# Softmax sums of a Perceiver layer inverted as columns, a new job order per head group, and the stage's end merged into the first MLP round

### What does this kernel compute?

```python
h = jnp.concatenate([x, latents], axis=1)
q = (latents @ q_w + q_b).reshape(b, k_len, NH, DH)
kv = (h @ kv_w + kv_b).reshape(b, p + k_len, NH, DH, 2)
kmat, v = (kv[..., 0], kv[..., 1])
attn = jnp.einsum('bkhd,bnhd->bhkn', q, kmat) / DH
attn = jnp.where(full_mask[:, None, None, :], attn, -jnp.inf)
attn = jax.nn.softmax(attn.astype(jnp.float32), axis=-1).astype(q.dtype)
attn_out = jnp.einsum('bhkn,bnhd->bkhd', attn, v).reshape(b, k_len, H)
attn_out = attn_out @ out_w + out_b + residual
out = rmsnorm(attn_out, postnorm_w)
out = jax.nn.gelu(out @ mlp_w1 + mlp_b1) @ mlp_w2 + mlp_b2
return out + residual
```

### What does the change do?

The context product of a head now puts the high part's block, the ones and the low part's block so that ScalarE copies 64 rows (sums and low product) at once into `cps`. A new job `r` transposes a group's copies (four transposes of 128x128), after which the sums are columns: VectorE inverts 128x8 values, spreads each over 32 elements, and a new job `b` turns them back with two transposes; VectorE then multiplies the group's sum straight from the PSUM bank. The low part of half of the values moves from GpSimd to VectorE. The job order in a group is new (`k` after the last `c`, `o`, `r` and `b` between others), and the last group's `c`, `r`, `b` and `o` are walked inside the first MLP round. The mask's row comes from another place, and GpSimd adds a row (the output bias) in that round which VectorE added before. What other hunks change are homes of these jobs and places in memory.

```diff
-    plan = [("q", 0, 0), ("k", 0, 0), ("v", 0, 0), ("y", 0, 0), ("v", 0, 1), ("y", 0, 1), ("s", 0, 0), ("q", 0, 1),
-            ("s", 0, 1), ("k", 0, 1), ("s", 0, 2), ("s", 0, 3), ("m", 0, 0)]
+    plan = [("q", 0, 0), ("k", 0, 0), ("v", 0, 0), ("y", 0, 0), ("q", 0, 1), ("s", 0, 0), ("v", 0, 1), ("y", 0, 1),
+            ("s", 0, 1), ("s", 0, 2), ("s", 0, 3), ("m", 0, 0), ("k", 0, 1)]
     for g in range(groups):
         u, i = divmod(g, 2)
         h, last = 4 * i, g == groups - 1
-        plan += [("e", u, h)]
+        out = [("o", u - 1, i)] if u else []
+        tail = each("L", 0) if last else [()] * 4
         if g:
             plan += [("c", u, 3) if i else ("c", u - 1, 7)]
         if u and not i:
-            plan += [("y", u, 0), ("y", u, 1), ("x", u - 1, 1)]
-        if last:
-            plan += [("e", u, h + 1), ("o", u - 1, i), ("x", u, 0), ("c", u, h), ("e", u, h + 2)] + TAIL[:2] + [
-                ("c", u, h + 1), ("e", u, h + 3)] + TAIL[2:] + [("c", u, h + 2)]
-            continue
-        plan += [("e", u, h + 1)]
+            plan += [("y", u, 0), ("e", u, h), ("y", u, 1)]
+        else:
+            plan += [("e", u, h)]
         if u < UNITS - 1:
             plan += [("v", u + 1, i)]
-        plan += score(g + 1, 0) + [("c", u, h)]
-        plan += [("e", u, h + 2)] + score(g + 1, 1) + [("c", u, h + 1)] + score(g + 1, 2)
-        if u:
-            plan += [("o", u - 1, i)]
-        if i:
-            plan += [("x", u, 0)]
-        plan += [("e", u, h + 3)] + score(g + 1, 3) + follow(g + 2, "q") + follow(g + 1, "m") + follow(g + 2, "k")
-        plan += [("c", u, h + 2)]
-    u = UNITS - 1
-    return plan + [("c", u, 7), ("x", u, 1), ("o", u, 0), ("o", u, 1)]
-
-
-TAIL = each("L", 0)
+        plan += [tail[0], ("e", u, h + 1)] + of(g - 1, "r") + score(g + 1, 0)
+        plan += (out if last else []) + [("c", u, h)] + score(g + 1, 1) + [tail[1], ("e", u, h + 2)]
+        plan += ([] if i else of(g - 1, "b")) + score(g + 1, 2) + (out if i and not last else [])
+        plan += [("c", u, h + 1)] + score(g + 1, 3) + [tail[2], ("e", u, h + 3), tail[3]]
+        plan += of(g + 2, "q") + of(g + 1, "m") + ([] if i else out) + (of(g - 1, "b") if i else [])
+        plan += [("c", u, h + 2)] + of(g + 2, "k")
+    return [e for e in plan if e]
+
+
 L1_PLAN = l1_plan()
-L1_JOBS = [e for e in L1_PLAN if e[0] not in "seyx"]
+L1_JOBS = [e for e in L1_PLAN if e[0] not in "sey"]
 L1_QK = [e for e in L1_PLAN if e[0] in "qk"]
+TURN_U = UNITS - 1
+MLP_TURN = ([F0[0], ("c", TURN_U, 7), ("r", TURN_U, 1), ("b", TURN_U, 1), F0[1], ("o", TURN_U, 0), ("o", TURN_U, 1)] +
+            F0[2:] + G0[:2] + each("L", 1) + G0[2:] + F1 + G1J)
...
-        while at + n < len(self.order) and self.order[at + n][0] in "OGov":
+        while at + n < len(self.order) and self.order[at + n][0] in "OGovrb":
...
-        put(1, Seg("mlp_in", MLP_IN, h, n, phase=4))
+        put(1, Seg("mlp_in", MLP_TURN, h, n, phase=4))
...
-        rcp = gel[:, 1, :].rearrange("p (s n) -> p s n", s=2)
-        cpart = sb("cpart", [P, 2, SEQ])
+        cps = sb("cps", [P, 2, SEQ])
+        rinv = sb("rinv", [P, 8])
+        spread = gel[:, 1, 0:2 * P].rearrange("p (f n) -> p f n", n=32)
-        lv = arena[:, 2 * PW + 2 * CW:LQK]
+        LV = 2 * PW + 2 * CW + VPAD
+        lvt = arena[:, LV:LQK].rearrange("p (t w) -> p t w", t=4)
...
+                if kind == "y" and i == 0:
+                    pool.wait_ge(vh_done, group + 1)
+                    g.tensor_tensor(v_part(0, True), v_raw(0), f32(v_part(0, False)), ALU.subtract).then_inc(vl_pool, 1)
+                if kind == "b":
+                    pool.wait_ge(ch_done, group + 1)
+                    g.tensor_tensor(lc[1][:, i, :], csum[:, i, :], f32(lc[0][:, i, :]), ALU.subtract).then_inc(cl_done, 1)
...
-                    if kind == "x":
-                        act.wait_ge(sum_done, group + 1)
-                        a_.activation(lc[0][:, i, :], csum[:, i, :], ACT.Copy).then_inc(ch_done, 1)
...
-                        row = 32 if i % 2 == 0 else 64
-                        hi_of(s, None, e, cpart[0:32, i % 2, :], src=ring[s.bank(e)][row:row + 32, 0:SEQ])
...
+                if kind == "b":
+                    act.wait_ge(ring_free, place(h, e) + 5)
+                    a_.activation(lc[0][:, i, :], csum[:, i, :], ACT.Copy).then_inc(ch_done, 1)
...
+                    if k >= 4:
+                        same = k - k % 4 - (3 if k % 4 < 2 else 1)
+                        act.wait_ge(ring_free, place(h, ("c", same // G1, same % G1)) + 5)
+                    if k >= 4:
+                        g = k // 4 - 1
+                        act.wait_ge(ring_full, place(h, ("r", g // 2, g % 2)) + 1)
+                    base, out = 64 - 64 * (i % 2), 64 * (i % 2)
+                    act.wait_ge(ring_full, at.job(e) + 1)
+                    a_.activation(cps[out:out + 64, i % 4 // 2, :], ring[at.bank(e)][base:base + 64, 0:SEQ],
+                                  ACT.Copy).then_inc(hi_done, 1 + at.outputs_after(e))
...
-                    if kind == "x":
-                        dve.wait_ge(ring_free, s.job(("c", u, 4 * i + 3)) + 5)
-                        v_.tensor_tensor(csum[:, i, :], csum[:, i, :], rcp[:, i, :], ALU.mult).then_inc(sum_done, 1)
...
-                    if kind == "c":
-                        if i % 4 == 0:
-                            dve.wait_ge(cl_done, s.h * 2 * UNITS + 2 * u + i // 4 - 2 + 3)
-                        r, top, sums = 32 * (i % 4), 32 * (i % 2), 64 - 64 * (i % 2)
-                        dve.wait_ge(ring_full, s.job(e) + 1)
-                        v_.reciprocal(rcp[r:r + 32, i // 4, :], bank[sums:sums + 32, 0:SEQ])
-                        dve.wait_ge(hi_done, s.job(e) + 1)
-                        v_.tensor_tensor(csum[r:r + 32, i // 4, :], bank[top:top + 32, 0:SEQ], cpart[0:32, i % 2, :],
-                                         ALU.add).then_inc(ring_free, 1)
...
+                if kind == "y" and i == 1:
+                    dve.wait_ge(vh_done, group + 1)
+                    v_.tensor_tensor(v_part(1, True), v_raw(1), f32(v_part(1, False)), ALU.subtract).then_inc(vl_dve, 1)
...
+                    if i % 4 == 0:
+                        dve.wait_ge(cl_done, h * 2 * UNITS + 2 * u + i // 4 + 1)
+                    r, top, low = 32 * (i % 4), 32 + 32 * (i % 2), 96 * (i % 2)
+                    dve.wait_ge(hi_done, at.job(e) + 1)
+                    v_.tensor_tensor(csum[r:r + 32, i // 4, :], bank[top:top + 32, 0:SEQ],
+                                     cps[low:low + 32, i % 4 // 2, :], ALU.add).then_inc(ring_free, 1)
...
+                if kind == "r":
+                    dve.wait_ge(ring_full, at.job(e) + 1)
+                    v_.reciprocal(rinv[:, :].rearrange("p (q s r) -> p s q r", q=2, s=2),
+                                  bank[:, :].rearrange("p (s q n) -> p s q n", s=2, q=2)[:, :, :, 32:65:32]
+                                  ).then_inc(ring_free, 1)
+                    dve.wait_ge(ring_free, at.job(e) + 5)
+                    v_.tensor_copy(spread, rinv[:, :].unsqueeze(2).broadcast_to([P, 8, 32])).then_inc(spread_done, 1)
+                if kind == "b":
+                    dve.wait_ge(ring_full, at.job(e) + 1)
+                    v_.tensor_tensor(csum[:, i, :], bank[:, 0:SEQ], csum[:, i, :], ALU.mult).then_inc(ring_free, 1)
...
-                        at = i // 2 * 160 + i % 2 * 64
...
-                                ins = t_.matmul(bank[0:96, 0:SEQ], lvt[:, kt, at:at + 96], lpt[z][:, head % 2, kt, :],
-                                                start=(z + kt == 0), stop=(z + kt == 4))
...
+                    start, rows = (LV + i // 2 * 160 - 32, P) if i % 2 == 0 else (LV + i // 2 * 160 + 64, 96)
...
+                            x = start + kt * VW
+                            ins = t_.matmul(bank[0:rows, 0:SEQ], arena[:, x:x + rows], lpt[z][:, head % 2, kt, :],
+                                            start=(z + kt == 0), stop=(z + kt == 4))
...
+                if kind == "r":
+                    last = ("c", u, 4 * i + 3)
+                    pe.wait_ge(hi_done, place(h, last) + 1)
+                    transposes(at, None, e, [cps[:, z, q * P:(q + 1) * P] for z in range(2) for q in range(2)])
+                if kind == "b":
+                    pe.wait_ge(spread_done, group + 1)
+                    transposes(at, None, e, [gel[:, 1, q * P:(q + 1) * P] for q in range(2)])
```

More of the change, by code:

```diff
@@ L136, in staged @@
     def staged(self):
-        return [e for e in self.order if e[0] in "VLv"]
+        return [e for e in self.order if e[0] in "VL"]
     def gelus(self):
@@ L246, in only, with home, place @@
     return found[0]
+def home(h, e):
+    return only("l1", h) if e in L1_JOBS else only("mlp_in", h, 4)
+def place(h, e):
+    return home(h, e).job(e)
 def build(nc, x, ctx, mask, wsets, packs, vrows, prows, lnps, latents, out):
@@ L634, in mlp_in @@
                     reload(0)
```

(128 more changed lines are left out.)

453 lines of the change are left out of this document (192 added, 261 removed).

### What did one profiled run look like?

How to read it: one execution, slowest core, us unless ns; L and a number is a source line. 1 busy time by engine, 2 the same in 40 slices (tenths; PEclk the granted TensorE clock), 3 DMA queues, 4 the chain that set the end, 5 groups by cost and what they waited for, 6 DMA issues and landing times.

```text
span 3613.7 us, 53762 instructions
## 1 busy us (share of the span) xinstructions
PE 3328.8 (92%) x19168; PEld 2893.3 (80%) x19168; DVE 2129.4 (59%) x3249; ACT 1634.1 (45%) x3169; POOL 1512.0 (42%) x1305
## 2 busy tenths in 40 slices
PE   7999999999999787769999999999999997777699
PEld 6888888888878677757878888888888786766577
DVE  5555566555562488884265555665555525888742
ACT  3444444444443456653244444444444434666432
POOL 5333344434352366563153434443434424565521
PEclk9999999999999889989999999999999998999799
DMA  3111111111111111112221111011111111010111
GB/s 106 46 43 36 44 35 36 47 32 47 33 56 53 54 27 39 25 30 70 76 85 32 47 32 47 27 48 35 44 35 46 44 55 61 22 39 20 42 59 38
DMA packets 67155, 161.83 MB, mean 45 GB/s; under 512 B 22160, under 2 KB 22800, under 8 KB 66000
## 3 DMA queue, kind: packets, MB, share of 16 engines
q1 hardware_dynamic: 63488, 148.75, 13.4%
q0 software_dynamic: 3536, 11.33, 1.0%
HBM read 138.68 MB, written 8.39 MB: 41 GB/s over the span
## 4 chain that ended last, share of the span: by engine, by line
PE 74%; DVE 15%; ACT 4%; POOL 4%; issue 2%; DMA 0%; SPq 0%; ACTq 0%; DVEq 0%; POOLq 0%
PE ring L1436 64%; DVE gel L1374 4%; PE scores L1436 4%; PE ring L1456 3%; DVE nml L1346 2%; DVE arena L1359 2%; DVE nms L1068 2%; POOL arena L698 1%; POOL hT_lo L564 1%; PE scores L1689 1%; ACT arena L978 1%; DVE gel L1376 1%; ACT probs L789 1%; POOL arena L712 1%; PE ring L1715 1%
## 5 line engine op out<-in xcount | busy, mean ns | idle before, releaser
L1436 PE MATMUL ring<-w_hi,arena 128*128 128x512 f32 x2176 | 742.2, 400 | 15.2 <-POOL arena L715 8.0
L547 POOL TENSOR_TENSOR w_lo<-w_raw,w_hi 128x1024 fp32r<-128x1024 f32 (+1 forms) x224 | 508.3, 2274 | 353.6 <-ACT w_hi L767 353.3
L564 POOL TENSOR_TENSOR arena<-tmp,arena 128x512 fp32r<-128x512 f32 x128 | 169.1, 1321 | 852.6 <-ACT arena L784 852.6
L1436 PEld LDWEIGHTS ring<-w_hi,arena 128*128 128x128 f32 x2176 | 415.6, 191 | 106.7 <-POOL arena L715 8.7
L1436 PE MATMUL ring<-hT_hi,w_hi 128*128 128x512 f32 (+1 forms) x1280 | 476.4, 372 | 7.6 <-POOL w_lo L547 3.7
L1436 PE MATMUL ring<-hT_lo,w_hi 128*128 128x512 f32 (+1 forms) x1280 | 474.4, 371 | 0.0
L1436 PE MATMUL ring<-hT_hi,w_lo 128*128 128x512 f32 (+1 forms) x1280 | 474.3, 371 | 0.0
L1436 PE MATMUL ring<-w_lo,arena 128*128 128x512 f32 x1088 | 432.7, 398 | 0.0
L1062 DVE TENSOR_TENSOR res<-ring,res 128x512 f32<-128x512 f32 x416 | 285.1, 686 | 229.9 <-PE ring L1436 223.3
L698 POOL TENSOR_TENSOR arena<-probs,arena 128x1024 fp32r<-128x1024 f32 x128 | 305.1, 2384 | 260.7 <-ACT arena L958 256.7
L1035 DVE SCALAR_TENSOR_TENSOR arena<-ring,pa,arena 128x512 fp32r<-128x512 f32 x256 | 191.8, 749 | 369.3 <-ACT arena L779 369.0
(11 more groups left out here) (109 smaller groups left out, 6904.7 us busy)
## 6 DMA issues: line engine op xcount, KB each, us to landing
w_raw<-wsets SPq DMA_DIRECT2D x208, 512.0 KB, 3.5
vr_raw<-vrows SPq DMA_DIRECT2D x52, 256.0 KB, 3.7
arena<-arena SPq DMA_DIRECT2D x32, 256.0 KB
res<-x SPq DMA_DIRECT2D x16, 256.0 KB, 3.6
latents<-res POOLq DMA_DIRECT2D x4, 1024.0 KB, 4.8
arena<-arena SPq DMA_DIRECT2D x32, 128.0 KB
res<-latents POOLq DMA_DIRECT2D x4, 1024.0 KB, 6.1
out<-res SPq DMA_DIRECT2D x16, 256.0 KB, 2.0
```

Of the source, the lines that this page charges most:

```text
L547: ins = g.tensor_tensor(W[1][:, lo:lo + width], w_raw[:, lo:lo + width], f32(W[0][:, lo:lo + width]), ALU.subtract)
L564: g.tensor_tensor(dst_lo, src, f32(dst_hi), ALU.subtract).then_inc(tmp_done, 1)
L1436: ins = t_.matmul(dst, lhs[a], rhs[b], start=(k == 0), stop=(k == n - 1))
```

### How fast was the old version?

| what | before |
|---|---|
| median of 3 runs | 3617.44 us (3613.76 to 3623.26) |
| the profiled execution's own time | 3615.52 us |
| span of the profile | 3613.7 us |
| mean granted TensorE clock | 0.965 |
| PE busy | 3328.8 us, 92% |
| DVE busy | 2129.4 us, 59% |
| ACT busy | 1634.1 us, 45% |
| POOL busy | 1512.0 us, 42% |

### What was expected?

The prediction took VectorE, with the ring of banks only it frees, to bound the two Perceiver stages. It put 65 us plus 8 us for the merged end, 73 a stage, 146 in all: 3617 to 3471 us, range 3425 to 3545.

### What happened to the run time?

| what | before | after |
|---|---|---|
| median of 4 runs | 3616.54 us | 3640.78 us |
| span of the profile | 3613.7 us | 3637.2 us |
| VectorE busy, whole span | 2129.4 us | 1987.8 us |
| TensorE busy, whole span | 3328.8 us | 3381.0 us |
| mean granted TensorE clock | 0.965 | 0.959 |

The account below looks back on a forecast made before the run.

Parts of the forecast that it names:

- the forecast for the whole change: Both Perceiver stages: 73 us less a stage, 146 us in all, from 3617 to 3471 us.
- VectorE is the bound, by busy time and by the chain of waits: Perceiver stages of 400 us: VectorE busy 327 us, TensorE 302 to 304; inversions 17.5% of the chain of waits.
- VectorE falls from 327 to about 235 us a stage: Each Perceiver stage: 64 inversions, 112.1 us, go; new inversions, spreads and the values' low part add some work.
- 10 us for inversions and spreads: VectorE, each stage: 16 eight-element inversions and 16 spreads, estimated from the 128x256 multiplication at 12.4 us for 16.
- the low part of the values, put at 8 us: VectorE, each stage: the low part of the values that comes from GpSimd adds some 8 us.
- TensorE gains 1 us of transposes a group: Perceiver groups: six more transposes, 1 us a group, 16 us a stage; TensorE from 303 to 319 us.
- the stage ends at 335 us: Each Perceiver stage: 65 us less, some idle time being left on the chain through exponential, high and low part.
- the new order covers the wait for the row DMA: TensorE in the Perceiver stage: row DMA waits of 21.4 us are better covered by the new job order.
- merging the stage's end into the MLP round gives 8 us a stage: Stage end, 1612 to 1636 us: merging takes away 8 of the 12 us in which TensorE idles.
- The way to the other side that I had named: Serial round holds the ring; each of 32 groups stalls some 3 us beyond the gain: 3715 us; chance of slower 0.03.

### Why was the prediction wrong?

The main cause: the Perceiver stage wasn't bound by VectorE in the way its 82% busy share suggested, so less could be won there than I had forecast, and what the change put in place of the inversions cost more than that. With the inversions of the kernel before cut from 256 to 8 elements each (most of the sums stay uninverted), and nothing put in their place, the kernel took 3542.0 us against 3617.9: 198 us less of inversions bought 76 us, where the forecast for the whole change was 146. The change as a whole then took back 99 us (3640.8 less 3542.0). 28 us of these are shown to be one instruction, the copy that spreads the inverted sums: with its input in PSUM in place of SBUF the kernel took 3612.6 us, 5 us less than the kernel before (ratio 0.9982, 0.997 to 0.9993). So this copy makes the change slower than the kernel before; why it doesn't gain more is shown in part.

Point by point:

- Forecast: VectorE is the bound, by busy time and by the chain of waits. Half right. The chain from 1290 to 1420 us gave the inversions 17.5% of the time in the stage, which would be 140 us over both stages of 400 us; cutting them short gave 76 us. When they went, other links took their place: a group of four heads fell from 24.56 to 22.38 us only, with VectorE then 65% busy and TensorE waiting for GpSimd's low part of the values (18.8 us of 320), the row DMA (18.1) and the exponential (9.5).
- Forecast: VectorE falls from 327 to about 235 us a stage. It fell to 253 and 257. The inversions themselves went as forecast, 112.1 to 3.1 us, but 10 us for inversions and spreads were too small: the copies alone took 28.1 us for 15, and the low part of the values, put at 8 us, took 17.1 us for 7. I had priced the copy by an instruction of the same size and not asked what GpSimd does at that moment. The copy takes 0.29 us beside an idle GpSimd, and 1.5 to 2.2 us while GpSimd subtracts the low part of the probabilities, since it ends only after that subtraction does; and it stands ahead of the maximum that the next scores wait for. With the inverted sums kept in PSUM the same copy took 0.42 us each time and the kernel 3612.6 us, 28 us less. The low part of the values on VectorE was held in the same way (2.44 us instead of 0.69), but on balance that cost nothing: moved back to GpSimd, the kernel took 3615.0 us with the new job order, and with the old one 3605.8 us against 3609.0, neither clear of noise.
- Forecast: TensorE gains 1 us of transposes a group. Right in size: the six transposes took 1.13 us a group (6.6 and 5.8 us for 11 groups). These are TensorE's rows by line and shape of the kernel after, 1280 to 1560 us:

```profile
L1526 PE MATMUL ring<-ident,cps 128*128 128x128 f32 x44 | 6.6, 272 | 0.0
L1526 PE MATMUL ring<-ident,gel 128*128 128x128 f32 x22 | 5.8, 356 | 0.0
```

- Forecast: the stage ends at 335 us, TensorE's work of 319 us and little idle time. This is the step that failed, by far the largest term. I took TensorE's work as nearly all that is left when VectorE gets light, with 16 us of idle time, 1 us for each of the 16 groups. By the windows of 360 us and the time of a group, an estimate, TensorE was busy 19.1 and idle 5.5 us in a group before, and busy 20.9 and idle 4.6 us after. With the inversions cut short in the kernel before it was busy 17.8 and idle 4.6 us. So in either kernel under 1 us of idle time a group went with VectorE's load; the rest of what the short inversions gave was shorter busy time of TensorE, at a clock of 0.90 and 0.92 in windows where the kernel before had 0.88 and 0.90. Even with the inversions cut short a stage is some 38 us shorter, not 65. The granted clock went the wrong way too: 0.87 and 0.88 before, 0.83 and 0.84 after, between TensorE's levels of 1.2 and 2.4 GHz. The 1.8 us that TensorE is busy longer in a group are 1.1 us of transposes and, for the rest, the same number of products taking longer: over the whole span the 256 score products took 121.2 us after 99.5.
- Forecast: the new order covers the wait for the row DMA. It did, 21.4 to 0.5 us a stage, and new waits came. With the old order put back in the changed kernel it took 3632.0 us, 9 less than with the new one; with the copy mended as well, the order was worth 4 us, not clear of noise, and with the transposes of the new jobs cut from six to two and the copy taken out 22 us. With the new order the clock in the stage was 0.84 to 0.88 in all runs of the changed kernel, with the old one put back 0.90 to 0.92 in all five, and in return the waits for the maxima grew (34.9 us after 15.5 from 1280 to 1600 us).
- Forecast: merging the stage's end into the MLP round gives 8 us a stage. It gave none. From the last row of maxima to the ninth low part of the MLP's activations it took 91.7 us after 89.8. TensorE is busier in the stretch from 1612 to 1636 us (15.3 us after 11.8), but what was pulled in there only waits later: VectorE stands idle 8.7 us at 1632 us for the first activation. With the end taken apart again the kernel took 3603.9 us against 3609.0 merged.
- The way to the other side that I had named, the serial round of copy, transpose, inversion, spread and transpose back costing 3 us more a group than it gave, was too large and only in part the right place. The loss does lie in the groups, but it is 1.0 us each, and of the round only the copy is shown to cost time: with four of the six transposes and the copy taken out the kernel took 3618.4 us in the new order, no less than the 3612.6 with the copy alone mended.

What stays open is some 54 to 67 us of the 99. The copy (28 us), the old order (4 to 22 us), the merged end and the low part on VectorE (none) have been tried. With the copy mended and the old order the kernel took 3609.0 us, 67 us over the 3542.0 of the short inversions; with the copy and four of the six transposes taken out, and the old order, 3596.4 us, 54 us over it. What the last two kernels still differ in are two more banks of the ring in each group, two lone transposes, the copy of 64 rows, the low part of half of the values on VectorE, the places of the output projections, the first jobs of the stage and the merged end. Their profiles say where the 58 us between the two profiled executions lie: TensorE is busy 34 us longer (3333.9 after 3300.0), 19 us of it in the two lone transposes of each group, and idle 24 us longer, as its waits for the maxima ahead of the score products grew from 27.1 to 63.0 us. Why the maxima come later no run shows. The time that TensorE is busy isn't its price either, as the transposes taken out in the new order gained nothing.

### What carries over to other kernels?

The share of a line in the chain of waits says what the line holds now, not what its removal gives: before building a replacement, cut the suspected instruction short in the old kernel and time that, for it shows what a replacement that costs nothing would win, all else being as it is. Price a new VectorE instruction by where its inputs lie and by what GpSimd runs beside it, not by its size; an input in PSUM made the copy's time steady. And where engines hand a job round in one fixed order, compare TensorE's busy and idle time for each round before and after: a lighter neighbour took less than 1 us a group off the idle time here.

### What did the runs show of the hardware?

- A VectorE copy of 128x256 from SBUF to SBUF, its input a broadcast of eight values, took 0.29 us alone and 1.5 to 2.2 us beside a GpSimd subtraction of 128x1024, ending 0.14 to 0.17 us after it in all 30 cases. With its input in PSUM it took 423 to 427 ns in all 32 cases. The page "SBUF — State Buffer" of the Trainium skill, section "Who interferes with whom", has VectorE instructions with at most one SBUF input and outside a two-port mode free of GpSimd, and the trace agrees.
- VectorE's inversion goes by the elements of a partition: 32x256 took 1751 ns, 32x8 201 ns and 128x8 204 ns. Turned into columns, a group's sums cost one inversion of 0.2 us instead of four of 1.75 us. That part of the idea held in full.
- The same work of TensorE in another order had another granted clock, 0.84 against 0.90 in the first window of the stage, with no gain or loss of the same size in time (3640.8 against 3632.0 us). The 256 score products for the maxima took 565 ns each in the changed kernel, 474 ns in the kernel before and 444 ns in the one with short inversions.
